# Head placements in an eight-core transformer kernel: full-height 0/1 products, one matrix set per group

**Trace summary.** One profiled execution on the slowest core, in us unless ns is written; L12 is line 12 of the kernel. 1 busy time (PEld: TensorE's weight loads), 2 busy tenths in 40 slices (PEclk: granted clock), 3 DMA queues, 4 the chain that ended last, 5 costly groups with the idle time before them and its releaser, 6 DMA issues.

```text
span 386.7 us, 7006 instructions; the slowest of 8 cores (377.4 to 386.7 us)
## 1 busy us (share of the span) xinstructions
PE 342.2 (88%) x2716; PEld 220.2 (57%) x2716; DVE 265.3 (69%) x439; ACT 204.5 (53%) x433; POOL 84.6 (22%) x139
## 2 busy tenths in 40 slices
PE   8899999999999999999999986536985799999692
PEld 5458454454445545454445443325764799999591
DVE  0654268889898988888896023467646678888756
ACT  3361567878787887878787841130542022333321
POOL 1003100444443333000000021350005114533103
PEclk9655559999999999999999996585798689999987
DMA  7391000000000000000000050087000000000000
GB/s 160 106 285 81 1 0 3 1 3 3 3 3 2 3 1 3 3 1 3 3 1 2 3 108 3 0 190 140 5 3 2 1 0 2 0 3 3 0 0 14
DMA packets 7863, 11.06 MB, mean 29 GB/s; under 512 B 1555, under 2 KB 6675, under 8 KB 7318
## 3 DMA queue, kind: packets, MB, share of 16 engines
q1 hardware_dynamic: 7296, 9.20, 9.9%
q0 software_dynamic: 384, 1.05, 1.2%
q10 hardware_dynamic: 150, 0.36, 0.3%
HBM read 7.14 MB, written 0.13 MB: 19 GB/s over the span
## 4 chain that ended last, share of the span: by engine, by line
PE 70%; ACT 11%; DVE 9%; DMA 5%; issue 3%; SPq 1%; POOL 1%; POOLq 0%; DVEq 0%; ACTq 0%
PE ps_lo L647 17%; PE ps_lo L635 16%; ACT probs L1112 8%; PE ps_hi L613 3%; PE ps_hi L935 3%; PE ps_hi L937 3%; PE ps_hi L936 3%; DMA w<-w_in 2%; PE ps_lo L548 2%; PE ps_lo L935 2%; PE ps_lo L549 2%; PE ps_lo L937 2%; PE ps_lo L936 2%; DMA k_rep<-qk_p 1%; PE ps_hi L824 1%
## 5 line engine op out<-in xcount | busy, mean ns | idle before, releaser
L1258 DVE TENSOR_REDUCE mx<-ps_hi 128x2 f32<-128x1024 f32 x128 | 151.0, 1221 | 39.4 <-PE ps_hi L613 37.9
L1112 ACT ACTIVATE probs<-ps_lo 128x512 f32<-128x512 f32 x256 | 134.1, 605 | 32.6 <-PE ps_lo L635 32.6
L635 PE MATMUL ps_lo<-q,k 64*128 64x512 f32 x256 | 89.7, 483 | 4.1 <-ACT q L1051 0.9
L647 PE MATMUL ps_lo<-probs,v_all 128*32 128x256 f32 x1024 | 70.6, 389 | 0.0
L635 PEld LDWEIGHTS ps_lo<-q,k 64*128 64x128 f32 x256 | 36.7, 188 | 57.7 <-ACT probs L1112 42.8
L613 PE MATMUL ps_hi<-k,q 64*128 64x512 f32 x256 | 59.6, 443 | 0.0
L647 PEld LDWEIGHTS ps_lo<-probs,v_all 128*32 128x32 f32 x1024 | 26.3, 109 | 27.9 <-ACT probs L1112 11.1
L613 PEld LDWEIGHTS ps_hi<-k,q 64*128 64x128 f32 x256 | 31.3, 202 | 6.0 <-issue 4.1
L1454 DVE SCALAR_TENSOR_TENSOR tok<-ps_hi,w_rt,tok 128x256 f32<-128x256 f32 (+1 forms) x64 | 29.0, 509 | 6.2 <-PE ps_hi L937 5.5
L444 POOL TENSOR_SCALAR mx_parts<-mx_whole 128x8 fp32r<-128x8 f32 x16 | 3.7, 233 | 130.3 <-DVE mx_whole L1265 65.9
L935 PE MATMUL ps_hi<-w_hi,op_hi 128*128 128x256 f32 (+1 forms) x84 | 25.7, 306 | 0.0
(11 more groups left out here) (274 smaller groups left out, 454.6 us busy)
## 6 DMA issues: line engine op xcount, KB each, us to landing
w_raw<-w_exp SPq DMA_DIRECT2D x4, 1024.0 KB, 12.0
q_rep<-qk_p SPq DMA_DIRECT2D x12, 128.0 KB, 5.1
k_rep<-qk_p POOLq DMA_DIRECT2D x8, 128.0 KB, 4.4
x0T<-x_t SPq DMA_DIRECT2D x2, 256.0 KB, 4.3
q<-mrow SPq DMA_DIRECT2D x32, 4.0 KB
q_rep<-seg_rows SPq DMA_DIRECT2D x2, 256.0 KB, 4.5
k_rep<-seg_rows SPq DMA_DIRECT2D x2, 256.0 KB, 5.0
k_rep<-qk_p SPq DMA_DIRECT2D x4, 128.0 KB, 5.3
```

The lines of the kernel that those rows point to most:

```text
L635: pe.matmul(score0_bank(n, s), k0[rows, k_at:k_at + P], q0[rows, q_at:q_at + QN], start=True, stop=True, tile_position=(s * BAND, 0)).then ...
L647: mm = pe.matmul(o_bank()[32 * r:32 * r + 32, 0:OW], v_all[:, at:at + 32], probs[:, n % P_RING, r * OW:(r + 1) * OW], start=(kb == 0), sto ...
L1112: act.activation(probs[:, n % P_RING, a * QN:(a + 1) * QN], score0_bank(n, a), ACT.Exp).then_inc(s0_free, 1)
L1258: dve.reduce_max(mx0[:, j % 2, c, :, i], max0_banks(m).rearrange("p (h n) -> p h n", h=2), AX_X).then_inc(max0_done, 1)
```

**Timings so far.**

| What | Value |
|---|---|
| Time, median of 3 (range) | 385.51 us (384.99 to 388.18) |
| Profiled execution: its time, and the span of its slowest core (core 6) | 388.89 us, 386.7 us |
| Spans of the 8 cores | 382.0, 380.7, 382.8, 380.9, 377.4, 382.8, 386.7, 380.0 us |
| Mean granted TensorE clock of the cores | 0.869 (core 6) to 0.905 (core 4) |
| TensorE, VectorE, ScalarE, GpSimd busy, core 6 | 88%, 69%, 53%, 22% of the span |
| Granted clock over 40 slices of the span (tenths) | 9655559999999999999999996585798689999987 |
| GpSimd, one two-input operation on 128x512 (line L435) | 1280 ns |
| VectorE, the copy of the 0/1 matrices, 128x640 (line L1247) | 0.49 us, from 10.10 us on |

**Task.**

```python
def _L0_attn_ref(x, Wq, Wk, Wv, Wo):
    # H, KV = 16, 4 heads of HD = 8; GROUPS = 4; s = 1024
    q = (x @ Wq).reshape(b, s, H, HD).transpose(0, 2, 1, 3)
    k = (x @ Wk).reshape(b, s, KV, HD).transpose(0, 2, 1, 3)
    v = (x @ Wv).reshape(b, s, KV, HD).transpose(0, 2, 1, 3)
    k = jnp.repeat(k, GROUPS, axis=1)
    v = jnp.repeat(v, GROUPS, axis=1)
    attn = jnp.einsum('bhqd,bhkd->bhqk', q, k) * scale
    attn = attn + slopes[None, :, None, None] * rel[None, None, :, :]
    attn = jax.nn.softmax(attn, axis=-1)
    out = jnp.einsum('bhqk,bhkd->bhqd', attn, v)
    return out.transpose(0, 2, 1, 3).reshape(b, s, H * HD) @ Wo

x = _layernorm(x + _L0_attn_ref(x, ...))
x = _layernorm(x + _L0_ffn_ref(x, ...))
x = _layernorm(x + _L1_attn_ref(x, ...))
x = _layernorm(x + _L1_ffn_ref(x, ...))
```

**Patch.** The four 32-row blocks of the 0/1 matrices become four sets of full height: set g is the old matrix times a column that is one in the 32 rows of group g and zero elsewhere. VectorE makes set 0 in place of its copy, GpSimd makes sets 1 to 3 before its other early work, and the placement matmuls contract over all 128 rows of the projection. Their number, columns and order stay. The constants that are loaded grow by four columns.

```diff
@@ -52,6 +52,8 @@
 W_FIRST = 2 * P
 W_PLACE = W_FIRST + G * DH
 W_MORE = W_PLACE + 5 * P
+W_GROUP = W_MORE + PAIRS + 1
+W_END = W_GROUP + G
 PLACED = 6 * G
 WARM = 9
 P_RING = 6
@@ -122,7 +124,7 @@
         sim_sb, sim_n, sim_sq = sb("sim_sb", [P, E]), sb("sim_n", [P, E]), sb("sim_sq", [P, E])
         gate_sb, rank_sb, half = sb("gate_sb", [P, E]), sb("rank_sb", [P, E]), sb("half", [P, E])
         early = ExitStack()
-        w0, place = sb("w0", [P, W_MORE + PAIRS + 1], F32, early), sb("place", [P, 5 * P], F32R, early)
+        w0, place = sb("w0", [P, W_END], F32, early), sb("place", [P, G * 5 * P], F32R, early)
         rows3, rows_r = sb("rows3", [3, S + P], F32, early), sb("rows_r", [3, S + P], F32R, early)
         early.close()
         w_hi = sb("w_hi", [P, E * (W3 + D)], F32R)
@@ -205,8 +207,8 @@
             sem(n) for n in ("ld_w0", "ld_more", "ld_rows0", "ld_dft", "ld_small", "ld_rows1"))
         ld_x, ld_we = [sem(f"ld_x{n}") for n in range(NQ)], [sem(f"ld_we{n}") for n in range(4)]
 
-        const_set, place_set, rows_set, w1_scaled, wk_set = (
-            sem(n) for n in ("const_set", "place_set", "rows_set", "w1_scaled", "wk_set"))
+        const_set, place_set, place_rest, rows_set, w1_scaled, wk_set = (
+            sem(n) for n in ("const_set", "place_set", "place_rest", "rows_set", "w1_scaled", "wk_set"))
         dft_a, dft_a_sb, dft_m, dft_m_sb, dft_c, dft_c_sb = (
             sem(n) for n in ("dft_a", "dft_a_sb", "dft_m", "dft_m_sb", "dft_c", "dft_c_sb"))
         sim_sq_set, sim_ss, sim_root, sim_step, sim_ready, gate_exp = (
@@ -411,6 +413,11 @@
             fill(v_all[:], 0.0)
             pool.wait_ge(const_set, 3)
             fill(v_all.rearrange("p (n c) -> p n c", c=32)[:, :, DH:DH + 1], 1.0)
+
+            pool.wait_ge(ld_more, 16)
+            for g in range(1, G):
+                pool.tensor_scalar(place[:, g * 5 * P:(g + 1) * 5 * P], w0[:, W_PLACE:W_MORE],
+                                   w0[:, W_GROUP + g:W_GROUP + g + 1], None, ALU.mult).then_inc(place_rest, 1)
 
             pool.wait_ge(ld_small, 7 * 16)
             pool.tensor_tensor(sim_sq[:], sim_sb[:], sim_sb[:], ALU.mult).then_inc(sim_sq_set, 1)
@@ -541,15 +548,17 @@
 
             def place_rows(n):
                 g, b, a = placement(n)
-                dst, at, rows = placed_bank(n), slice(a * QN, (a + 1) * QN), slice(g * STRIP, (g + 1) * STRIP)
+                dst, at, first = placed_bank(n), slice(a * QN, (a + 1) * QN), g * 5 * P
                 if b is None:
-                    mm = pe.matmul(dst, place[rows, 4 * P:5 * P], kk[rows, at], start=True, stop=True)
+                    mm = pe.matmul(dst, place[:, first + 4 * P:first + 5 * P], kk[:, at], start=True, stop=True)
                 else:
-                    pe.matmul(dst, place[rows, b * P:(b + 1) * P], q_hi[rows, at], start=True, stop=False)
-                    mm = pe.matmul(dst, place[rows, (2 + b) * P:(3 + b) * P], q_lo[rows, at], start=False, stop=True)
+                    hi, lo = first + b * P, first + (2 + b) * P
+                    pe.matmul(dst, place[:, hi:hi + P], q_hi[:, at], start=True, stop=False)
+                    mm = pe.matmul(dst, place[:, lo:lo + P], q_lo[:, at], start=False, stop=True)
                 mm.then_inc(placed_ps, 1)
 
             def place_group(g):
+                pe.wait_ge(place_rest, g)
                 for n in range(4 * g, 4 * g + 4):
                     if n == 5:
                         pe.wait_ge(placed_dve, 1)
@@ -1244,7 +1253,8 @@
             dve.wait_ge(ld_rows0, 16)
             dve.tensor_copy(rows_r[:], rows3[:]).then_inc(rows_set, 1)
             dve.wait_ge(ld_more, 16)
-            dve.tensor_copy(place[:], w0[:, W_PLACE:W_MORE]).then_inc(place_set, 1)
+            dve.tensor_scalar(place[:, 0:5 * P], w0[:, W_PLACE:W_MORE], w0[:, W_GROUP:W_GROUP + 1], None,
+                              ALU.mult).then_inc(place_set, 1)
             q_second(0)
             k_second(0)
             dve.wait_ge(placed_ps, 2)
@@ -1528,7 +1538,7 @@
     start = 2.0 ** -0.5
     slope = np.array([start * start ** i for i in range(H)], np.float32)
     first = (slope.view(np.uint32) & np.uint32(0xFFFFF000)).view(np.float32)
-    more = np.zeros((P, 5 * P + PAIRS + 1), np.float32)
+    more = np.zeros((P, 5 * P + PAIRS + 1 + G), np.float32)
     for g in range(G):
         for s in range(2):
             for r in range(DH):
@@ -1545,6 +1555,7 @@
                 more[s * BAND + BIAS0, 5 * P + 2 * g + b] = first[head]
                 more[s * BAND + BIAS0 + 1, 5 * P + 2 * g + b] = slope[head] - first[head]
         more[g * STRIP + DH:g * STRIP + 2 * DH, 5 * P + PAIRS] = -1.0
+        more[g * STRIP:(g + 1) * STRIP, 5 * P + PAIRS + 1 + g] = 1.0
     rows01 = np.zeros((2, 2 * DH, QN), np.uint16)
     rows01[1, 0, :KN] = rows01[1, DH, KN:] = 0x3F80
     return {"ident": np.eye(P, dtype=np.float32), "c_cos": np.cos(angle).astype(np.float32),
```

**Forecast.** TensorE at half clock was taken to bound the first 50 us; gains of 4.5, about 2.5 and about 3 us make 10 us, less 2 us given back: 385.5 - 8 = 377.5 us, range 371.5 to 384.5.

**After the run.** The edit saved 3.1% of the run time.

The changed kernel takes 375.0 us (median of 4 runs, 373.09 to 375.9) against 386.23 us for the kernel before beside it: a ratio of 0.9688, 95% interval 0.9623 to 0.9754, or 11 to 12 us less. Ratios leave out executions in which the cores of one die ran slower than the others at a lower clock; the medians are of all. The spans of its eight cores are 367.7 to 371.3 us.

What follows compares the result with a forecast made beforehand.

Steps and rivals of the forecast that it cites:

- rows in use bring the clock back: First 50 us: full-height placements bring TensorE's clock back some microseconds after 13 us and mostly keep it.
- the rival put on record for the run with 32 rows: Placements reading 32 rows: gain from anything else moved, or clock follows busy time alone; 374 to 377 us; no chance given.
- the thin stretch before the placements: From 8 to 12 us, with 1.82 us of matmuls in 4.00; the clock falls after it.
- The sum of 10 us before the main loop: Front of the kernel: gains of 4.5 us, about 2.5 and about 3 at full clock make 10 us.
- the middle term: Values and frequency products before the main loop: some 7 us at half clock give about 2.5 us.
- The groups of placements ahead of the values: Three groups fall from 4.00 us to about 2.5 each, where ScalarE and VectorE hold them; gain 4.5 us.
- The last placements and first turns: Last placements and first turns of the main loop: gain about 3 us, GpSimd's chain to the maxima ending last.
- GpSimd's chain to the row maxima: At the last placements and first turns of the loop, this chain ends last; that term gives about 3 us.
- later dips of the clock take 2 us back: After the main loop's start: later clock dips give back some of the lead; 2 us taken off the 10.
- The rival, that the front stays and the extra work delays it: First groups: clock ignores rows, GpSimd's and VectorE's work delays, later dip hits slowest core; 388 us; over 1% slower 0.05.

**Why the prediction was right in its mechanism and short in its size.**

The main cause of the measured gain (385.5 us forecast to fall to 377.5 us, measured 375.0 us beside 386.23 us before) is the clock that is granted to TensorE while heads are placed. The kernel before ran its placements, and all the small products between them, at a granted clock of 0.50 for most of the stretch from about 12 us to the first turns of the main loop at 51 us, though TensorE was busy nearly all of it (38.08 of 39.00 us on core 1 from 12 to 51 us). With the same products over 128 rows three of the eight cores never leave 1.00 in it, three others leave it for 3 to 7 us in all, and cores 2 and 3 for 10 us from about 32 us on. The proof is one run: the changed kernel with only the rows read by the placements set back to 32 took 1.0008 times the time before (0.9963 to 1.0053), and its row for 20 to 24 us is the old one, 4.00 us busy and a clock of 0.50. With 64 rows a little under half of the gain was left (0.986, 0.9812 to 0.9908).

- **That rows in use bring the clock back: right.** It was read from one core of the kernel before, where the clock was 0.50 among 32-row placements at 26 us, 1.00 at 36 us behind 128-row products, and 0.50 at 40 us among placements again. That reading was thin: in the same execution cores 0, 1, 3, 5 and 6 stayed at 0.50 through the same run of 128-row products. What shows the step right is the pair of kernels that differ in these rows alone. The added rows multiply zeros of the matrices, so that it is not the useful work that counts. If the clock followed busy time alone, the rival put on record for the run with 32 rows, that run would have been as fast as the changed kernel (374 to 377 us), since TensorE is busy for 4.00 of 4.00 us in it; it was as slow as the kernel before, 11 to 12 us above the changed one: busy time of 32-row products did not bring the clock back.
- **That the clock is lost at about 13 us through the thin stretch before the placements, and comes back some microseconds later: wrong on six of eight cores.** The changed kernel has this stretch too (2.55 us of products in 8 to 12 us on core 2) and keeps 1.00 through it and up to 32 us there; only cores 4 and 6 dip early, are back at about 15 us, and take 1.3 us longer to the values than the others. In the kernel before, eight more products that filled the stretch moved the fall from a median of 11.9 us to 16.9 us and did not change the time (1.0005, 0.9977 to 1.0034). So the 32-row placements that follow are enough to lose the clock and to stay without it; the thin stretch set when, and by itself cost a short dip on two cores.
- **The sum of 10 us before the main loop: too small, mostly by the middle term.** The groups of placements ahead of the values were put at 4.5 us and gave 5.3 us (17.14 to 11.88 us on core 1), and TensorE, not ScalarE or VectorE, stayed the fullest engine there (3.82, 3.57 and 3.56 us of 4.00 at 16 to 20 us). The values and the frequency products were taken for some 7 us at half clock and put at 2.5 us; the stretch from them to the product on the row maxima was 12.67 us long, fell to 8.68 us and gave 4.0 us. The last placements and first turns were put at 3 us and gave 3.3 us (11.44 to 8.16 us); the run with full height in the first sixteen placements alone lost these 3.3 us in that stretch, and some 5 us in all. Together 12.6 us, less 0.4 us by which core 1 started its placements later.
- **That GpSimd's chain to the row maxima would end last ahead of the last placements: right.** TensorE waits 1.64 us for it. On cores 2 and 3 the clock falls after that gap, and their main loop starts some 1 to 2 us later than on the cores that keep it throughout; core 2 is the slowest one of the profiled execution. The gap alone does not cause the fall, since cores 0, 1 and 5 have it too and keep their clock; what does stays open.
- **That later dips of the clock take 2 us back: wrong.** This was taken from core 3 of the kernel before, which at its first output product led core 2 by 4.3 us and ended 1.9 us ahead; over core 6 it led by 6.0 us and ended 5.8 us ahead. From the last output product of the main loop to the end of the span the eight cores took 151.5 to 158.4 us before, median 155.3 us, and that core had the longest; after the change they took 154.5 to 155.8 us, median 155.3 us. The start of the main loop moved by 11.5 us in the median over the cores and the span by 11.6 us, so the whole lead reached the end.
- **The rival, that the front stays and the extra work delays it: wrong.** GpSimd's three sets took 1.9 to 2.3 us each and not 1.6 us, VectorE's 0.55 us in place of 0.49 us. With that work kept and the rows set back the kernel was as fast as before, so it is off the path: on core 2 the three sets are ready at about 11, 13 and 15 us, and the placements that need them start at 14.1, 16.4 and 19.1 us.

The two misses of size point the same way: 2.6 us in the sum and 2 us in what was taken off. They more than cover the difference between the forecast gain of 8 us and the measured one of 11 to 12 us. Core 1, on which the stretches were measured, kept its clock and became 13 us shorter; the time goes by the slowest core, which in the profiled execution had the dip at 32 us.

**What to carry to other kernels.**

Where TensorE is busy all the time and its clock row still says 0.50, look at the rows that its products use, before looking for idle time: products with few rows may be padded to full height with zeros at no cost in columns, and putting back only the rows that are read shows whether that is the cause. Price such a change stage by stage at the full clock, with the engine that then ends last (here three engines nearly level, and once a GpSimd queue). And do not take the return of the clock, or a give-back, from one core: look at all eight.

**What the runs showed of the hardware.**

- In windows of 0.2 us of core 2 of the changed kernel the granted clock read 1.00 up to 32.4 us, 0.63 in the window after, and 0.50 from there to 42.6 us. So the 0.56 of its window from 32 to 36 us holds a stretch at each.
- At equal busy time (4.00 of 4.00 us) the granted clock was 0.50 with 32-row placement products, and with 128-row ones it was back at 1.00 at about 15 us on the two cores that had lost it early. On cores 2 and 3, which lost it at about 32 us, some 2 us with placements of 128 rows did not bring it back, and the first scores, over 64 rows, then ran at 0.50 up to the main loop; on core 0 the same scores ran at 1.00, where it had not been lost. With 64 rows in the placements it went up and down: on one core 0.50, 0.86, 1.00 and 0.50 in turn between 12 and 40 us. No run here tells by what rule rows are weighed. Nor did 128 rows bring the clock back each time. The first row is of the kernel before, where core 0 computes the values over 128 rows; the second and third are of the changed kernel, where cores 3 and 0 compute first scores over 64 rows.

```profile
core 0: us, PE busy (x) PEld busy (x) DVE busy (x) ACT busy (x) POOL busy (x), PEclk, DMA share, GB/s
28.00:32.00 4.00, 4.00 (x19) 3.65 (x18) 2.52 (x3) 0.00 (x0) 0.00 (x0) 0.50 0.47 195
```

```profile
core 3: us, PE busy (x) PEld busy (x) DVE busy (x) ACT busy (x) POOL busy (x), PEclk, DMA share, GB/s
36.00:40.00 4.00, 4.00 (x15) 2.86 (x16) 2.78 (x3) 3.30 (x7) 0.00 (x0) 0.50 0.00 0
```

```profile
core 0: us, PE busy (x) PEld busy (x) DVE busy (x) ACT busy (x) POOL busy (x), PEclk, DMA share, GB/s
36.00:40.00 4.00, 3.93 (x28) 1.56 (x25) 3.97 (x4) 3.81 (x8) 0.00 (x0) 1.00 0.00 0
```

- A matrix times a 0/1 column on GpSimd took 1892 to 2252 ns for 128x640 on core 1 of the changed kernel, where its plain conversion of 128x512 took 610 ns (median) and its two-input subtraction of that size 1279 ns (mean) on core 2. Scaled by columns from that subtraction, as an estimate, 640 would take 1.6 us; the trace shows 1.2 to 1.4 times that.
